# Writing out the last turn of a recommendation kernel: the last gathered rows in a pack of their own, layer 2 ahead of them, and four blocks of dot products moved by the engines instead of by DMA

## The chip, the cores and the metric

The kernel runs on one core of a Trainium2 chip. The metric is the device time of one execution in microseconds (us); lower is better. A NeuronCore has five engines that run their own instruction streams and meet only at semaphores: TensorE (PE, matrix products), VectorE (DVE), ScalarE (ACT), GpSimd (POOL) and SyncE (SP, here only a queue that issues DMAs). ACT and POOL issue DMAs too.

## The reference

For each of 2048 samples: look up 26 embedding rows of 128 numbers, add the dense row as vector 0, take all dot products of the 27 vectors with each other (351 pairs), and feed them with the dense row to a network of three layers.

```python
e = jnp.stack([tbl_0[ids[:, 0]], ..., tbl_25[ids[:, 25]]], axis=1)
combined = jnp.concatenate([dense_features[:, None, :], sparse_features], axis=1)
interactions = jnp.einsum('bfd,bgd->bfg', combined, combined)      # 27 x 27 a sample
iu0, iu1 = np.triu_indices(F + 1, k=1)                             # the 351 pairs f < g
z = jnp.concatenate([dense_features, interactions[:, iu0, iu1]], axis=1)
h = jnp.concatenate([z, r_dense_features], axis=1)                 # 607 features
h = jnp.maximum(h @ W_top1 + b_top1, 0.0)                          # 512
h = jnp.maximum(h @ W_top2 + b_top2, 0.0)                          # 256
y = h @ W_top3                                                     # 1
```

## The kernel before

The batch is cut into 8 turns (0 to 7) of 256 samples; a turn has two halves b = 0 and 1 of 128 samples. In each turn:

- **Vectors.** Ten small tables are looked up on PE: a one-hot matrix made on DVE, times the table (L336, L337), moved to `vecT` by ACT (L708). The other 16 vectors come by indirect DMAs that POOL issues, 16 a half (L304), each fetching 128 rows of one table into `rows[b]`. PE transposes them in packs of four (`transpose`, L352) into PSUM; ACT (L721) or DVE (L542) moves a pack to `vecT`.
- **Gram.** `gram(turn, b)` makes the dot products of all 27 vectors, two samples a matmul, 32 + 32 matmuls in the PSUM tile `psT` (r = 0) and as many in `psG` (r = 1) (L374). A matmul's result stands in four groups of 32 partitions; ACT moves groups q = 0, 1 and DVE q = 2, 3 to the SBUF tile `gsb` (L729, L512), 27 partitions x 432 elements a move.
- **Spread.** In `gsb` a partition is a vector f and a column a vector g. Layer 1 wants many pairs on the partitions. So the columns are taken in nine triples (g = 3t, 3t + 1, 3t + 2), and the `HEIGHT[t]` partitions f below them are put at partition `OFFSET[t]` of `terms` by one DMA each (`spread_triple`, L215). SP issues them, nine a half. `terms` has 3 such columns of pairs and the dense column.
- **Layers, one turn late.** ACT rounds `terms` to `terms_high` (L749), DVE makes the rest, `terms_low` (L586), PE multiplies (layer 1: L392, L393, L397; layer 2: L408 to L410; layer 3: L420), ACT and DVE make `h1_high` and `h1_low`.

The order on each engine is written out by hand. Turns 1 to 7 run in one hardware loop on PE (L452), with layers 1 to 3 of the turn before between the parts of the turn. ACT, DVE and SP already have turn 7 written out. After turn 7 its own layers remain, with nothing beside them: the dense column's share of layer 1 for all four chunks (L480 to L482), 28 matmuls whose result is thrown away (`WARM`, L488, into `psT`), and then the pairs' share (L494, L495, L499), layer 2 and layer 3. In this last spread SP issues triples 5, 8, 7, ACT 6, 4 and POOL 0 to 3. ACT waits for all nine and rounds the pairs of half 1 (L758).

The lines in which the last part of turn 7 hangs together on PE:

```python
pe.wait_ge(scalar_gram, TURNS * 4); pe.wait_ge(vector_gram, TURNS * 4)
for n in range(WARM): pe.matmul(psT[:, n % 2, 0:SPAN], ...)
pe.wait_ge(high_ready, TURNS * 2 + 1)
```

Of the kernel before, what the change touches and what calls it, by code (L numbers as in the profile page):

```python
# [4 lines left out]
P = 128  # L5
D = 128
BATCH = 2048
TURNS = 8
# [22 lines left out]

QUADS = 4
# [14 lines left out]
assert BIAS_ROW < P  # L47
# [18 lines left out]
def build(nc, dense_t, gather_ids, lookup_ids, gather_tables, lookup_tables, w_terms, w2, b2, w3, out):  # L66
# [4 lines left out]
    with ExitStack() as ctx:  # L71
# [47 lines left out]
        psT = psum("psT", [P, 2, 512])  # L119
        psG = psum("psG", [P, 2, 512])  # L120
# [5 lines left out]
        ids_in = [sem(f"ids_in{n}") for n in range(2)]  # L126
        dense_in = sem("dense_in")
# [35 lines left out]
        SPREAD = 16 * TRIPLES  # L163


        ACT_TRIPLES, POOL_TRIPLES, SP_TRIPLES = [6, 4], [0, 1, 2, 3], [5, 8, 7]
# [10 lines left out]
        def pack_moved(turn, b, k):  # L177

            if k in V_PACKS[b]:
                each = [len(v) for v in V_PACKS]  # L180
                return vector_packs, turn * sum(each) + b * each[0] + V_PACKS[b].index(k) + 1
            each = [len(s) for s in S_PACKS]
            return scalar_packs, turn * sum(each) + b * each[0] + S_PACKS[b].index(k) + 1

# [27 lines left out]
        def spread_triple(queue, b, t, done=None):  # L212

            flat = "p j s -> p (j s)"
            queue.dma_start(terms[OFFSET[t]:OFFSET[t] + HEIGHT[t], b, 0:COLS, :].rearrange(flat),  # L215
                            gsb[ROWS * b:ROWS * b + HEIGHT[t], COLS * t:COLS * (t + 1), :].rearrange(flat))\
                 .then_inc(spread_in[b] if done is None else done, 16)

        @block.sync
        def _(sp):  # L220
# [11 lines left out]
            def spread(turn, b, triples=range(TRIPLES)):  # L232
# [5 lines left out]
                for t in triples:  # L238
                    spread_triple(sp, b, t)
# [18 lines left out]
            def ids_and_spreads(turn, more):  # L258
# [7 lines left out]
                spread(turn, 1, range(TRIPLES) if more else SP_TRIPLES)  # L266
# [18 lines left out]
        def _(pool):  # L285
# [9 lines left out]
            for turn in range(TURNS):  # L295
                if turn == 1:
                    pool.wait_ge(idx_in[1], 16)
                for b in range(2):
                    for s, table in enumerate(gather_tables):
# [7 lines left out]
                        ).then_inc(gathered[b][k], 16)  # L307
# [3 lines left out]
            for t in POOL_TRIPLES:  # L311
                spread_triple(pool, 1, t, pool_spread_in)

        @block.tensor
        def _(pe):
# [24 lines left out]
            def transpose(turn, b, k, first=False):  # L340
                pe.wait_ge(gathered[b][k], (turn + 1) * (16 * pack_slots(k)))
# [9 lines left out]
                for s in range(pack_slots(k)):  # L351
# [100 lines left out]
            with pe.Fori(1, TURNS) as turn:  # L452
# [17 lines left out]


            last_turn = TURNS - 1
            pe.wait_ge(high_ready, TURNS * 2)
            pe.wait_ge(low_ready, TURNS * 2)
# [10 lines left out]
            pe.wait_ge(scalar_gram, TURNS * 4)  # L485
            pe.wait_ge(vector_gram, TURNS * 4)
# [21 lines left out]
        def move_gram(move, b, r, q):  # L508
# [3 lines left out]
            return move(gsb[ROWS * b:ROWS * b + VECTORS, :, at:at + PAIRS].rearrange("f v (h g) -> f v h g", h=2),  # L512
                        gram_banks(r)[ROWS * q:ROWS * q + VECTORS, :, 0:IN_BANK * 2 * VECTORS]
                        .rearrange("f h (g w) -> f w h g", w=2 * VECTORS)[:, y:y + VECTORS, :, :])

        def pack_places(b, k):
            n = pack_slots(k)
# [4 lines left out]
        def _(dve):  # L522
# [17 lines left out]
            def pack(turn, b, k):  # L540
                dve.wait_ge(pack_ready, turn * (2 * PACKS) + b * PACKS + k + 1)
                dve.tensor_copy(*pack_places(b, k)).then_inc(vector_packs, 1)  # L542

            def gram(turn, b, r, first=False):
# [4 lines left out]
                for q in (2, 3):  # L549
                    last = move_gram(dve.tensor_copy, b, r, q)  # L550
                last.then_inc(vector_gram, 1)

# [27 lines left out]
            def low_last(first, end):  # L580
                dve.tensor_tensor(terms_low[:, 1, first:end, :], terms[:, 1, first:end, :],
                                  terms_high[:, 1, first:end, :].bitcast(fp32), ALU.subtract).then_inc(low_ready, 1)
# [15 lines left out]
            dve.memset(terms[P - 32:P, :, 0:COLS, :], 1.0).then_inc(bias_row_ready, 1)  # L598
# [20 lines left out]
            def one_turn(turn, more, first=False):  # L619
# [27 lines left out]
                if more:  # L647
                    make_onehot(turn + 1, 2)
                if not more:
                    low_terms(turn, 0)  # L650
                    dve.wait_ge(high_ready, TURNS * 2)
                    low_last(COLS, TERMS)
                for r in range(2):
                    gram(turn, 1, r)
# [5 lines left out]
            dve.wait_ge(high_ready, TURNS * 2 + 1)  # L660
            low_last(0, COLS)
# [4 lines left out]
        def _(act):  # L666
# [52 lines left out]
            def pack(turn, b, k, moved=scalar_packs):  # L719
                act.wait_ge(pack_ready, turn * (2 * PACKS) + b * PACKS + k + 1)  # L720
                act.activation(*pack_places(b, k), ACT.Copy).then_inc(moved, 1)  # L721

            def gram(turn, b, r, first=False):
# [4 lines left out]
                for q in (0, 1):  # L728
                    last = move_gram(lambda to, of: act.activation(to, of, ACT.Copy), b, r, q)  # L729
                last.then_inc(scalar_gram, 1)  # L730
                if first and r == 1:

                    act.wait_ge(vector_gram, 2 * b + 1)
                    for q in (2, 3):
                        last = move_gram(lambda to, of: act.activation(to, of, ACT.Copy), b, r, q)
                    last.then_inc(vector_gram, 1)

# [13 lines left out]
            def high_last_dense():  # L751

                act.activation(terms_high[:, 1, COLS, :], terms[:, 1, COLS, :], ACT.Copy).then_inc(high_ready, 1)

            def high_last_pairs():
                act.wait_ge(spread_in[1], TURNS * SPREAD - 16 * len(POOL_TRIPLES))
                act.wait_ge(pool_spread_in, 16 * len(POOL_TRIPLES))
# [191 lines left out]
```

## Time and profile before

| what | us |
|---|---|
| median of 3 runs (lowest, highest) | 351.18 (350.76, 351.68) |
| the profiled execution | 350.92 |
| its span, first to last instruction | 349.1 |
| PE busy | 333.3 (95%) |
| DVE busy | 264.2 (76%) |
| ACT busy | 196.5 (56%) |
| POOL busy | 245.8 (70%) |
| mean granted TensorE clock | 0.995 of full speed |

All times further down are us from the first instruction of the profiled execution. The busy shares are means over the whole span. The page's 40 slices show PE at 9 tenths in all but slices 1, 4, 5, 6, 39 and 40, and POOL at 7 tenths, which is a gather of 0.95 us in every 1.25 us, from slice 2 to slice 37. In the last two slices DVE stands at 2 and 1 tenths and ACT at 2.

### The profile page before, as it was taken

The numbers are of one execution on the slowest core, as the hardware profiler recorded it, in microseconds if no ns is written. First come the engines' busy times: TensorE is split into PE (matmuls) and PEld (weight loads), VectorE is DVE, ScalarE is ACT, GpSimd is POOL, SyncE is SP. The second block draws the span as 40 slices with busy tenths as digits, with TensorE's granted clock in tenths as the row PEclk, the third lists the DMA queues.
The fourth block names the chain that finished last, engine by engine and source line by source line (L and its number), as shares of the span: only waits on it lengthen the run. The fifth ranks groups of instructions, "written<-read, shape, count | busy, mean of one in ns | idle before, by whom it ended". The sixth has DMA issues, their size and how long they took to land.

```text
span 349.1 us, 10547 instructions
## 1 busy us (share of the span) xinstructions
PE 333.3 (95%) x4338; PEld 322.9 (92%) x4338; DVE 264.2 (76%) x221; ACT 196.5 (56%) x358; POOL 245.8 (70%) x267
## 2 busy tenths in 40 slices
PE   7998779999999999999999999999999999999986
PEld 7797779999999999999999999999899999999986
DVE  7999769996697867976698767968689666964421
ACT  4689968765347444565447544574537544473522
POOL 6777777777777777777777777777777777777020
PEclk9999989999999999999999999999999999999999
DMA  7996324352334333352333423342332523222100
GB/s 289 389 371 210 90 61 110 99 160 61 103 102 129 84 79 96 88 158 57 101 105 81 129 71 95 98 146 62 105 82 80 152 59 100 72 68 55 37 23 2
DMA packets 22509, 38.89 MB, mean 111 GB/s; under 512 B 6892, under 2 KB 11740, under 8 KB 22492
## 3 DMA queue, kind: packets, MB, share of 16 engines
q1 hardware_dynamic: 13762, 21.26, 19.2%
q0 software_dynamic: 8320, 16.83, 18.7%
q10 hardware_dynamic: 410, 0.59, 0.5%
q8 instruction: 9, 0.15, 0.2%
q14 instruction: 8, 0.07, 0.1%
HBM read 35.52 MB, written 0.01 MB: 102 GB/s over the span
## 4 chain that ended last, share of the span: by engine, by line
PE 41%; POOL 37%; issue 13%; DMA 4%; DVE 3%; ACT 1%; DVEq 0%; ACTq 0%; POOLq 0%
POOL rows L304 37%; PE psT L336 9%; PE psT L337 8%; PE psT L374 4%; PE psT L333 4%; PE psG L374 3%; DMA rows<-tbl,idx 3%; DVE onehot L534 2%; PE psM L392 2%; PE psM L397 2%; PE psM L393 2%; PE psT L352 1%; PE psG L352 1%; PE psM L408 1%; PE psM L410 1%
## 5 line engine op out<-in xcount | busy, mean ns | idle before, releaser
L304 POOL DMA_INDIRECT rows<-tbl,idx x256 | 242.9, 949 | 79.4 <-issue 75.9
L534 DVE TENSOR_TENSOR onehot<-psI,row_number 128x2048 fp32r<-128x2048 f32 x79 | 177.3, 2281 | 24.8 <-ACT psI L682 13.3
L336 PE MATMUL psT<-onehot,table_high 128*128 128x256 f32 x608 | 149.3, 287 | 2.6 <-issue 1.9
L337 PE MATMUL psT<-onehot,table_low 128*128 128x256 f32 x608 | 146.8, 283 | 0.0
L336 PEld LDWEIGHTS psT<-onehot,table_high 128*128 128x128 f32 x608 | 116.2, 191 | 4.6 <-issue 3.7
L337 PEld LDWEIGHTS psT<-onehot,table_low 128*128 128x128 f32 x608 | 116.4, 191 | 0.0
L708 ACT ACTIVATE vecT<-psT 128x256 f32<-128x256 f32 x80 | 51.0, 637 | 58.2 <-PE psT L337 51.0
L374 PE MATMUL psT<-vecT 128*59 128x54 f32 x1024 | 32.4, 224 | 2.6 <-ACT vecT L708 1.4
L374 PEld LDWEIGHTS psT<-vecT 128*59 128x59 f32 x1024 | 30.4, 139 | 4.8 <-issue 1.6
L374 PE MATMUL psG<-vecT 128*59 128x54 f32 x1024 | 30.5, 218 | 0.0
L729 ACT ACTIVATE gsb<-psT 27x432 f32<-27x432 f32 x32 | 16.7, 522 | 23.1 <-PE psT L374 19.8
L374 PEld LDWEIGHTS psG<-vecT 128*59 128x59 f32 x1024 | 29.1, 134 | 0.0
L392 PE MATMUL psM<-terms_high,w_high 128*128 128x256 f32 x112 | 28.6, 288 | 0.0
L393 PE MATMUL psM<-terms_high,w_low 128*128 128x256 f32 x112 | 27.9, 282 | 0.0
L512 DVE COPY gsb<-psT 27x432 f32<-27x432 f32 x32 | 19.4, 606 | 11.2 <-PE psT L374 7.9
L592 DVE SCALAR_TENSOR_TENSOR h_low<-psM,h_high 128x256 fp32r<-128x256 f32 x30 | 12.7, 422 | 17.6 <-ACT h_high L762 17.4
L762 ACT ACTIVATE h_high<-psM 128x256 fp32r<-128x256 f32 x30 | 11.5, 384 | 25.5 <-PE psM L397 23.3
L682 ACT ACTIVATE psI<-ids 128x512 f32<-128x512 int32 x35 | 23.4, 669 | 2.1 <-DMA ids<-lookup_ids 2.1
L729 ACT ACTIVATE gsb<-psG 27x432 f32<-27x432 f32 x32 | 16.7, 521 | 9.7 <-PE psG L374 9.5
L392 PEld LDWEIGHTS psM<-terms_high,w_high 128*128 128x128 f32 x112 | 21.3, 190 | 0.4
L721 ACT ACTIVATE vecT<-psG 128x512 f32<-128x512 f32 x32 | 21.3, 741 | 0.0
L393 PEld LDWEIGHTS psM<-terms_high,w_low 128*128 128x128 f32 x112 | 21.3, 190 | 0.0
(82 smaller groups left out, 389.9 us busy)
## 6 DMA issues: line engine op xcount, KB each, us to landing
ids<-lookup_ids SPq DMA_DIRECT2D x35, 256.0 KB
raw_table<-tbl SPq DMA_DIRECT2D x10, 512.0 KB, 10.9
rows<-tbl,idx POOLq DMA_INDIRECT x256, 2.5
raw_w<-w_terms SPq DMA_DIRECT2D x5, 256.0 KB, 15.4
terms<-dense_t SPq DMA_DIRECT2D x8, 128.0 KB
first_ids<-lookup_ids SPq DMA_DIRECT2D x1, 768.0 KB, 8.7
terms<-gsb SPq DMA_DIRECT2D x16, 39.0 KB
terms<-gsb SPq DMA_DIRECT2D x16, 36.0 KB
```

What stands on the lines that cost most here:

```text
L304: pool.indirect_dma_start(out=rows[b][:, s, :], out_offset=None, in_=table, in_offset=bass.IndirectOffsetOnAxis(ap=idx[:, 2 * turn + b, s: ...
L336: pe.matmul(o, table_high[u][:, k, :], hot, start=k == 0, stop=False)
L337: last = pe.matmul(o, table_low[u][:, k, :], hot, start=False, stop=k == BLOCKS - 1)
L374: last = pe.matmul(gram_banks(r)[64 * t:64 * t + PAIR_WIDE, h, g * 2 * VECTORS:(g + 1) * 2 * VECTORS], vecT[:, at:at + 2, :].rearrange("d ...
L392: pe.matmul(o, w1_high[:, j, w], terms_high[:, :, j, :], start=j == 0, stop=False)
L393: pe.matmul(o, w1_low[:, j, w], terms_high[:, :, j, :], start=False, stop=False)
L512: return move(gsb[ROWS * b:ROWS * b + VECTORS, :, at:at + PAIRS].rearrange("f v (h g) -> f v h g", h=2), gram_banks(r)[ROWS * q:ROWS * q + ...
L534: dve.tensor_tensor(onehot[u % HOTS][:, :, :], (psM[:, 0, 0:SPAN] if first and u == 0 else psI[n][:, u % 2, :]) .unsqueeze(1).to_broadcast ...
L682: act.activation(psI[q % 2][:, 0:n, :], ids[q % 2][:, 0:n, :], ACT.Copy).then_inc(ids_spread[q % 2], 1)
L708: act.activation(vecT[:, :, 1 + GATHERS + u], psT[:, u % 2, 0:SPAN], ACT.Copy)\
L721: act.activation(*pack_places(b, k), ACT.Copy).then_inc(moved, 1)
L729: last = move_gram(lambda to, of: act.activation(to, of, ACT.Copy), b, r, q)
```

## The change

Five things, all in turn 7 but the first.

1. **Places of the triples, in every turn.** The nine triples get new partitions in `terms`: triples 5 to 8 now begin at 96, 64, 32 and 0. Triple 7 is 23 instead of 24 high, the bias row goes to 127. Triple 0 (two rows) no longer has a place in one piece and goes as two DMAs of one row, to partitions 31 and 63. A spread is ten DMAs instead of nine.
2. **PE's last turn is written out** after the loop.
3. **The last gathered row of half 1** (`LAST_ROWS`, slot 15) has a semaphore of its own. Pack 3 of that half has three rows; the fourth is transposed alone into `psG` and moved by ACT. Both stand after the first half of layer 2's second chunk, so that 12 of layer 2's matmuls are ahead of them where 0 were.
4. **Only part of the last Gram goes through `gsb`.** In half 1 the moves to `gsb` take 15 x 240 elements a group instead of 27 x 432, and the spread has six DMAs (POOL three, SP two, ACT one). Triples 5 to 8 are copied straight from PSUM to `terms` by `move_straight`, eight copies on ACT and eight on DVE, 17 to 26 partitions x 96 elements each.
5. **Around these:** `psT` and `psG` become two halves of one tile `psTG`; the dense columns of both halves are rounded together; half 0's pairs are rounded between the two Gram moves; `store_y` of turn 6 comes later; the `WARM` matmuls wait for `straight`.

```diff
+LAST_ROWS = GATHERS - 1
-HEIGHT = [2, 5, 8, 11, 14, 17, 20, 24, 26]
-OFFSET = [sum(HEIGHT[:t]) for t in range(TRIPLES)]
-BIAS_ROW = sum(HEIGHT)
+HEIGHT = [2, 5, 8, 11, 14, 17, 20, 23, 26]
+OFFSET = [None, 26, 55, 84, 113, 96, 64, 32, 0]
+FIRST_ROWS = [31, 63]
+PIECES = [(0, f, 1, to) for f, to in enumerate(FIRST_ROWS)] + [(t, 0, HEIGHT[t], OFFSET[t]) for t in range(1, TRIPLES)]
+SMALL = 5
+BIAS_ROW = P - 1
...
-        ACT_TRIPLES, POOL_TRIPLES, SP_TRIPLES = [6, 4], [0, 1, 2, 3], [5, 8, 7]
+        ACT_PIECES, POOL_PIECES, SP_PIECES = [3], [2, 1, 0], [5, 4]
...
+            def transpose_last_rows(turn):
+                pe.wait_ge(scalar_gram, turn * 4 + 2)
+                pe.wait_ge(vector_gram, turn * 4 + 2)
+                pe.wait_ge(last_rows_in, 16)
+                pe.transpose(psG[:, 0, 0:P], rows[1][:, LAST_ROWS, :], ident[:, :]).then_inc(pack_ready, 1)
...
-            with pe.Fori(1, TURNS) as turn:
+            with pe.Fori(1, TURNS - 1) as turn:
...
+            transpose(last_turn, 1, 0)
+            transpose(last_turn, 1, 1)
+            layer2(last_turn - 1, 0, FIRST)
+            transpose(last_turn, 1, 2)
+            layer2(last_turn - 1, 0, SECOND)
+            layer2(last_turn - 1, 1, FIRST)
+            transpose(last_turn, 1, 3)
+            transpose_last_rows(last_turn)
+            layer2(last_turn - 1, 1, SECOND)
+            gram_ready_to_go(last_turn, 1)
+            pe.wait_ge(scalar_packs, TURNS * sum(len(s) for s in S_PACKS) + 1)
+            gram(last_turn, 1)
+            layer3(last_turn - 1)
...
-            pe.wait_ge(scalar_gram, TURNS * 4)
-            pe.wait_ge(vector_gram, TURNS * 4)
+            pe.wait_ge(straight, 2)
             for n in range(WARM):
...
+        def move_straight(move, t, q):
+            y = q % 2 * VECTORS + COLS * t
+            return move(terms[OFFSET[t]:OFFSET[t] + HEIGHT[t], 1, 0:COLS, ROWS * q:ROWS * (q + 1)]
+                        .rearrange("f v (h g) -> f v h g", h=4),
+                        psTG[ROWS * q:ROWS * q + HEIGHT[t], :, 0:IN_BANK * 2 * VECTORS]
+                        .rearrange("f h (g w) -> f w h g", w=2 * VECTORS)[:, y:y + COLS, :, :])
...
+            def gram_straight():
+                for t in range(SMALL, TRIPLES):
+                    for q in (0, 1):
+                        last = move_straight(copy, t, q)
+                last.then_inc(straight, 1)
...
-                for r in range(2):
-                    gram(turn, 1, r)
-                move_y(turn - 1)
-                if not more:
+                    high_last_dense()
+                    gram(turn, 1, 0, n=COLS * SMALL)
+                    high_last_pairs(0)
+                    gram(turn, 1, 1, n=COLS * SMALL)
                     act.wait_ge(scalar_gram, turn * 4 + 4)
                     act.wait_ge(vector_gram, turn * 4 + 4)
-                    for t in ACT_TRIPLES:
-                        spread_triple(act, 1, t)
-                store_y(turn - 1)
+                    for piece in ACT_PIECES:
+                        spread_piece(act, 1, piece)
+                    move_y(turn - 1)
+                    gram_straight()
...
-            high_last_pairs()
+            high_last_pairs(1)
+            store_y(last_turn - 1)
```

The instruction order shows three places. First PE at the last packs of turn 7, before; L352 is a transpose, L408 to L410 layer 2, L374 the Gram.

```order
L408 MATMUL psM<-h_high,w_high 128x256 [waits w2_low_ready,mlp_moved]
...
L352 MATMUL psT<-ident,rows 128x128 [waits scalar_packs]
L352 MATMUL psT<-ident,rows 128x128 x3
L344 ISA [waits gathered1_3]
L352 MATMUL psT<-ident,rows 128x128 [waits vector_packs]
L352 MATMUL psT<-ident,rows 128x128 x3
L402 REGISTER_ALU
L408 MATMUL psM<-h_high,w_high 128x256 [waits mlp_moved]
...
L374 MATMUL psT<-vecT 59x54 [waits vector_packs]
```

The same place on PE now, where the lines are L365 and L373 for the transposes, L428 to L430 for layer 2 and L394 for the Gram:

```order
L365 MATMUL psTG<-ident,rows 128x128 [waits scalar_packs,gathered1_2]
L365 MATMUL psTG<-ident,rows 128x128 x3
L428 MATMUL psM<-h_high,w_high 128x256 [waits mlp_moved]
...
L365 MATMUL psTG<-ident,rows 128x128 [waits vector_packs,gathered1_3]
L365 MATMUL psTG<-ident,rows 128x128 x2
L373 MATMUL psTG<-ident,rows 128x128 [waits last_rows_in,vector_gram,scalar_gram]
L428 MATMUL psM<-h_high,w_high 128x256 [waits mlp_moved]
...
L394 MATMUL psTG<-vecT 59x54 [waits vector_packs,scalar_packs]
```

Twelve layer 2 matmuls now stand between pack 2 and pack 3, and six behind the last row; before, all eighteen stood behind pack 3.

Second, ACT from the second Gram move of turn 7 on. Before:

```order
L729 ACTIVATE gsb<-psG 27x27x16 [waits gram_ready]
L729 ACTIVATE gsb<-psG 27x27x16
L773 ACTIVATE y<-psM 128x64 [waits y_stored,mlp_ready]
L215 DMA terms<-gsb 20x384 [waits vector_gram,scalar_gram]
L215 DMA terms<-gsb 14x384
L777 DMA y_out<-y 4x64 [waits mlp_moved]
L758 ACTIVATE terms_high<-terms 128x384 [waits pool_spread_in,spread_in1]
```

ACT now, L783 being every plain copy:

```order
L783 ACTIVATE gsb<-psTG 15x15x16 [waits gram_ready]
L783 ACTIVATE gsb<-psTG 15x15x16
L228 DMA terms<-gsb 8x384 [waits vector_gram,scalar_gram]
L849 ACTIVATE y<-psM 128x64 [waits y_stored,mlp_ready]
L783 ACTIVATE terms<-psTG 17x3x32 x2
L783 ACTIVATE terms<-psTG 20x3x32 x2
L783 ACTIVATE terms<-psTG 23x3x32 x2
L783 ACTIVATE terms<-psTG 26x3x32 x2
L834 ACTIVATE terms_high<-terms 128x384 [waits pool_spread_in,spread_in1,straight]
L853 DMA y_out<-y 4x64 [waits mlp_moved]
```

One DMA issue went, eight copies came in behind the one that is left and behind the copy of `y`, and the store of `y` went behind the rounding.

Third, PE from the dense share of the last layer 1 to its pairs' share, before:

```order
L480 MATMUL psM<-terms_high,w_high 128x256 [waits mlp_moved]
L481 MATMUL psM<-terms_high,w_low 128x256
L482 MATMUL psM<-terms_low,w_high 128x256
L488 MATMUL psT<-onehot,table_high 128x256 [waits vector_gram,scalar_gram]
L488 MATMUL psT<-onehot,table_high 128x256 x27
L494 MATMUL psM<-terms_high,w_high 128x256 [waits high_ready]
```

And now:

```order
L521 MATMUL psM<-terms_high,w_high 128x256 [waits mlp_moved]
L522 MATMUL psM<-terms_high,w_low 128x256
L523 MATMUL psM<-terms_low,w_high 128x256
L528 MATMUL psTG<-onehot,table_high 128x256 [waits straight]
L528 MATMUL psTG<-onehot,table_high 128x256 x27
L534 MATMUL psM<-terms_high,w_high 128x256 [waits high_ready]
```

The 28 matmuls keep their place and their number; what they wait for is no longer the last move to `gsb` but the last copy out of PSUM on both engines.

## Rows read from the trace of the kernel before

**Rows 1.** The gathers: line, engine, count, ns shortest/median/longest, first and last start.
```profile
L304 POOL DMA_INDIRECT rows<-tbl,idx x256: 941/946/1155, 3.0 to 322.7; - x128
```

**Rows 2.** The chain that ended last, 322 to 338 us: start us, us, what.
```profile
322.71 2.50 DMA rows<-tbl,idx
...
331.79 0.60 DVE gsb L512
332.41 0.62 DVE gsb L512
...
333.65 0.56 POOL terms L215
...
334.30 1.02 POOL terms L215 x2
335.32 2.28 DMA terms<-gsb
...
337.68 0.53 ACT terms_high L758
```

**Rows 3.** PE's timeline in turn 7: start us, us, instructions, [idle before <-releaser].
```profile
292.33 0.38 PE L336 MATMUL psT<-onehot,table_high 128*128 128x256 f32 x1 [0.29 <-issue]
...
324.46 0.60 PE L352 MATMUL psT<-ident,rows 128*128 128x128 f32 x4
325.33 0.65 PE L352 MATMUL psT<-ident,rows 128*128 128x128 f32 x4 [0.27 <-DMA rows<-tbl,idx]
325.74 0.36 PE L408 MATMUL psM<-h_high,w_high 128*128 128x256 f32 x1
...
328.07 1.94 PE L374 MATMUL psT<-vecT 128*59 128x54 f32 x64
329.84 1.90 PE L374 MATMUL psG<-vecT 128*59 128x54 f32 x64
```

**Rows 4.** PE's timeline behind turn 7.
```profile
333.49 0.28 PE L482 MATMUL psM<-terms_low,w_high 128*128 128x256 f32 x1
333.61 3.51 PE L488 MATMUL psT<-onehot,table_high 128*128 128x256 f32 x28
338.26 0.39 PE L494 MATMUL psM<-terms_high,w_high 128*128 128x256 f32 x1 [1.14 <-ACT terms_high L758]
```

**Rows 5.** DVE's timeline, the last pack of turn 7.
```profile
326.02 0.72 DVE L542 COPY vecT<-psT 128x512 f32<-128x512 f32 x1 [1.34 <-PE psT L352]
```

**Rows 6.** ACT's timeline, end of turn 7.
```profile
328.55 0.62 ACT L749 ACTIVATE terms_high<-terms 128x512 fp32r<-128x512 f32 x1
329.07 0.30 ACT L753 ACTIVATE terms_high<-terms 128x128 fp32r<-128x128 f32 x1
...
331.79 1.06 ACT L729 ACTIVATE gsb<-psG 27x432 f32<-27x432 f32 x2 [0.62 <-PE psG L374]
332.87 0.23 ACT L773 ACTIVATE y<-psM 128x64 f32<-128x64 f32 x1
333.11 1.66 ACTq L215 DMA_DIRECT2D terms<-gsb  x2
```

**Rows 7.** ACT's groups by shape: busy us, mean ns of one, idle before.
```profile
L729 ACT ACTIVATE gsb<-psG 27x432 f32<-27x432 f32 x32 | 16.7, 521 | 9.7 <-PE psG L374 9.5
L762 ACT ACTIVATE h_high<-psM 128x256 fp32r<-128x256 f32 x30 | 11.5, 384 | 25.5 <-PE psM L397 23.3 <-PE psM L499 2.1
...
L773 ACT ACTIVATE y<-psM 128x64 f32<-128x64 f32 x8 | 1.8, 224 | 0.6 <-PE psM L420 0.4
```

**Rows 8.** The spread's DMA issues by queue: ns, first and last start.
```profile
L215 SPq DMA_DIRECT2D terms<-gsb x138: 617/734/810, 48.0 to 334.6; - x138
```

**Rows 9.** Stretches: length, busy us (count) PE PEld DVE ACT POOL, granted clock, DMA, GB/s.
```profile
42.00:44.40 2.40, 1.30 (x11) 0.85 (x8) 1.23 (x1) 2.12 (x3) 1.89 (x2) 1.00 0.22 55
44.40:46.00 1.60, 0.66 (x4) 0.42 (x4) 1.40 (x2) 1.51 (x4) 1.18 (x2) 0.93 0.16 41
...
45.90:49.10 3.20, 2.77 (x56) 2.77 (x58) 2.12 (x1) 1.99 (x5) 2.59 (x3) 0.50 0.27 67
```

More of the change, by code:

```diff
@@ L183, in pack_moved, with slots_in_turn @@
             return scalar_packs, turn * sum(each) + b * each[0] + S_PACKS[b].index(k) + 1
+        def slots_in_turn(turn, b, k):
+            return pack_slots(k) - (isinstance(turn, int) and turn == TURNS - 1 and b * k == PACKS - 1)
         def pack_bank(b, k):
@@ L230, in load_dense, with spread @@
                   .then_inc(dense_in, 16)
-            def spread(turn, b, triples=range(TRIPLES)):
+            def spread(turn, b, pieces=range(len(PIECES))):
                 if turn == b == 0:
@@ L265, in ids_and_spreads @@
                     load_ids(turn + 1, 4)
-                spread(turn, 1, range(TRIPLES) if more else SP_TRIPLES)
+                spread(turn, 1, range(len(PIECES)) if more else SP_PIECES)
             def one_turn(turn, more):
@@ L648, in one_turn @@
                     make_onehot(turn + 1, 2)
+                else:
+                    low_last_dense()
+                for r in range(2):
+                    gram(turn, 1, r, n=VECTORS if more else COLS * SMALL)
                 if not more:
-                    low_terms(turn, 0)
-                    dve.wait_ge(high_ready, TURNS * 2)
-                    low_last(COLS, TERMS)
-                for r in range(2):
-                    gram(turn, 1, r)
+                    gram_straight()
             one_turn(1, True, True)
@@ L659, in _ @@
             one_turn(TURNS - 1, False)
-            dve.wait_ge(high_ready, TURNS * 2 + 1)
-            low_last(0, COLS)
+            for b in range(2):
+                low_last_pairs(b)
             for c in range(CHUNKS1):
@@ L720, in pack, with copy, gram @@
                 act.wait_ge(pack_ready, turn * (2 * PACKS) + b * PACKS + k + 1)
-                act.activation(*pack_places(b, k), ACT.Copy).then_inc(moved, 1)
-            def gram(turn, b, r, first=False):
+                act.activation(*pack_places(b, k, slots_in_turn(turn, b, k)), ACT.Copy).then_inc(moved, 1)
+            def copy(to, of):
+                return act.activation(to, of, ACT.Copy)
+            def gram(turn, b, r, first=False, n=VECTORS):
                 if r == 0 and not first:
@@ L728, in gram @@
                 for q in (0, 1):
-                    last = move_gram(lambda to, of: act.activation(to, of, ACT.Copy), b, r, q)
+                    last = move_gram(copy, b, r, q, n)
                 last.then_inc(scalar_gram, 1)
@@ L734, in gram, with gram_straight, move_last_rows @@
                     for q in (2, 3):
-                        last = move_gram(lambda to, of: act.activation(to, of, ACT.Copy), b, r, q)
+                        last = move_gram(copy, b, r, q)
                     last.then_inc(vector_gram, 1)
+            def gram_straight():
+                for t in range(SMALL, TRIPLES):
+                    for q in (0, 1):
+                        last = move_straight(copy, t, q)
+                last.then_inc(straight, 1)
+            def move_last_rows():
+                act.wait_ge(pack_ready, TURNS * (2 * PACKS) + 1)
+                act.activation(vecT[:, P:SPAN, 1 + LAST_ROWS], psG[:, 0, 0:P], ACT.Copy).then_inc(scalar_packs, 1)
             def weights_to_bank(j):
```

101 lines of the change are left out of this document (62 added, 39 removed).

## The prediction

> **What bounds the kernel now.** I read the gathers first. POOL issues 256 of them, from 3.0 to 322.7 us, each 0.946 us [rows 1]; that is (322.7 - 3.0) / 255 = 1.254 us from one to the next, busy plus 0.3 us of issue, and the pace never breaks. Nothing in turns 0 to 7 can end the kernel earlier than the last gather starts. The change leaves POOL's stream of gathers as it is. So the whole question is what happens from 322.71 to the end of the span at 349.1, 26.4 us.
>
> The chain of waits gives that tail in order [rows 2]: the last gather lands at 325.21; PE transposes it at 325.33 after an idle 0.27, does 18 matmuls of layer 2, and begins the Gram at 328.07 and its second half at 329.84 [rows 3]; both engines move it to `gsb`, DVE being last at 332.41 + 0.62 = 333.03; POOL issues four spread DMAs, the last at 335.32, which takes 2.28 to land (337.60); ACT rounds at 337.68 for 0.53; PE starts the pairs' share of layer 1 at 338.26. From there to 349.1 (10.84 us) nothing is changed but the place of one small store, so the term to find is the new start of that layer 1.
>
> PE's own queue has a second path to the same point, and the reader should look at it twice. The throwaway matmuls run from 333.61 for 3.51 and PE is then idle 1.14 [rows 4]. They are 28 at 0.12 each, so 3.36 us pass before the next matmul can start: PE could have begun at 336.97. That path now has 338.26 - 336.97 = 1.29 us of slack.
>
> **The change part by part.**
>
> *PE's last turn written out.* At the start of turn 7 PE shows an idle 0.29 put to issue [rows 3], behind the loop's branch. The loop now ends there and the code runs on. I take 0.3 off; bounds are 0 and 0.3, and as the packs below no longer wait for the last gather, it reaches the Gram. In the written-out code the register instructions before waits go too; no gap is seen at them, so nothing.
>
> *Last row alone, layer 2 ahead.* Pack 2's four transposes started at 324.46 and, since four go from 325.33 to 325.74, took 0.41; PE could go on at 324.87 and did so at 325.33. 0.46 goes, less about 0.1 for one more change between transposes and layer 2: 0.36. The three rows before the last land 1.25 us ahead of it, and the last one at 325.21, before PE comes to them (324.87 - 0.30 + 12 x 0.12 + 0.1 = 326.1), so no wait is left. What is late next is the move of that pack: DVE began 0.69 after the first transpose of its pack and took 0.72 [rows 3, 5]; with three of four columns about 0.6, so 1.3 us after pack 3 begins. PE has there 4 transposes and 6 matmuls, 0.41 + 0.72 + 0.1 = 1.23. These balance, and ACT's one column is shorter. Together with the first part the Gram starts 0.66 earlier, at 327.41; bounds are 0 (the packs or the fetch of new code hold it) and 0.8.
>
> *Shorter moves to `gsb`.* ACT's moves from PSUM lie on a line: 64 elements 224 ns, 256 elements 384 ns, that is 171 ns + 0.833 ns an element, which gives 531 for 432, and 521 was measured [rows 7]. 240 elements are 371 ns. DVE's two took 0.60 and 0.62 [rows 2]; I take 0.40 each for 240, by 1.05 ns an element less than at 432, bounded by 0.34 (in proportion) and 0.6. So 0.41 off the pair, and all moves to `gsb` are done at 333.03 - 0.66 - 0.41 = 331.96.
>
> *Six spread DMAs instead of nine.* POOL started 0.62 after the moves ended and the last of four began 1.67 after the first; the last of three begins 0.65 + 0.51 = 1.16 after. It lands at 331.96 + 0.62 + 1.16 + 2.28 = 336.02. SP has two at about 0.73 [rows 8], ACT one, both landing sooner. ACT could round from 336.10 to 336.63, where it was 337.68 to 338.21: 1.58 us earlier. If this were all, layer 1 would start at 336.68. A one-row DMA is a shape that no row shows; its neighbours in `terms<-gsb` take 617 to 810 ns to issue whatever their height, so I put it at nothing either way, and 0.2 at most.
>
> *The straight copies, and who waits for them.* ACT runs, in this order: the DMA issue, `y`, eight copies. The issue of two took 1.66 [rows 6], one is 0.83; it began 0.08 after the moves ended. So: 331.96 + 0.08 + 0.83 = 332.87, `y` with gaps 0.25 to 333.12, then eight copies of 96 elements. By the line one is 171 + 80 = 251 ns. Are they overlapped? The two rounding instructions at 328.55 and 329.07 are (0.52 apart, 0.62 long), the two Gram moves are not: 1.06 for 2 x 0.521 [rows 6, 7]. The copies are made like the Gram moves: from another group of 32 partitions each time. I take 0.265 each, 2.12 together, done at 335.24. Bounds: 8 x 0.15 = 1.2 (overlapped) and 8 x 0.384 = 3.1 (each as dear as 256 elements). DVE does its eight from 331.98 with no DMA issue and no `y` before them, so it is done first, unless a copy there costs over 0.4.
>
> ACT itself has room: its last DMA to wait for is in at 336.02. But PE's throwaway matmuls now wait for the copies as well, because they overwrite the PSUM that the copies read. PE has the dense share done at about 333.77 - 0.66 = 333.1, sits idle until 335.30 (2.2 us), and only then runs 28 matmuls of 0.12: 3.36, to 338.66. The pairs' share is behind them in PE's queue. It starts at 338.66 where it started at 338.26: **0.40 later**, though the terms are ready 2 us before that.
>
> The Trainium skill, page "ScalarE: Activation LUTs", section "What ACT_TABLE_LOAD costs", says that an ACTIVATE without pointer operands takes 186 ns + 0.833 ns an element and that back-to-back ones overlap by about 93 ns. The slope is that of rows 7. The overlap is not in the Gram moves of rows 6. With it the eight copies would take 8 x 173 ns = 1.38 us instead of 2.12 and layer 1 would start 0.3 earlier than before instead of 0.4 later.
>
> *In the other turns.* A spread has one DMA more, 0.73 us of SP [rows 8]. In turn 7 the rounding of half 0, which needs that spread, ran at 328.55 [rows 6]; one issue more would put it at 329.3, and it now stands behind a Gram move that ends after 330, so it is hidden. In earlier turns the rounding comes a turn later. If the cover were gone, 0.7 once; POOL's pace would hide it anyway until the last turn. Rounding both dense columns is shorter than what stood there (0.62 + 0.30). `store_y` of 0.55 stands behind the rounding, in ACT's wait for layer 1.
>
> *Sum.* 350.92 + 0.40 = 351.3 for the profiled execution, whose own time is 0.26 under the median of three, 351.18; the same shift there gives 351.6. I say 351.4.
>
> **The rivals.**
>
> 1. *The clock falls in the new idle stretch* (slower). PE now stands idle 2.2 us before its last 15 us, all of which is PE-bound. The trace has one fall of the granted clock: from 42.0 to 46.0 PE was busy 1.30 + 0.66 of 4.0 us, and then the clock was 0.50 (1.2 GHz instead of 2.4) in the whole stretch 45.9 to 49.1 [rows 9]. PE work at half speed for those 3.2 us and a little beside them costs some 1.7 us. That gives 351.3 + 1.7 = 353.0. For it: the stretch would be as idle as that one. Against it: what ran in 42 to 46 were short transposes, here there are dense matmuls on both sides, and the idle 1.14 at 337.1 [rows 4] did no harm.
> 2. *The copies overlap* or are cheaper. With 1.2 instead of 2.12 layer 1 starts at 337.7, 0.5 earlier than before: 350.4.
> 3. *The Gram does not start earlier.* If fetching new code, or the packs, eat the 0.66, all behind it shifts: 350.92 + 0.40 + 0.66 = 352.0.
> 4. *The throwaway matmuls do not hold layer 1* (faster). Then it starts at 336.68: 350.92 - 1.58 = 349.3. It needs the copies to be done by 333.3, 0.2 us after `y`; in ACT's written order I see no way but an error in my reading of the wait.
>
> **How the numbers follow.** Forecast 0.44, rival 1 0.26, rival 2 0.13, rival 3 0.10, rival 4 0.04, other 0.03. The bounds of the copies alone give -0.5 to +1.4 around before, rival 1 adds up to 2.1: the range is 350.2 to 353.2. A difference of 0.3% is 1.05 us, about what a measurement can tell from none. Faster by that: rival 4 and a part of what is left, 0.07. Slower by that: rival 1, and half of rival 3, 0.32. The rest, 0.61, is within.
>
> **What would show it.** Right: the Gram at about 327.4; the last spread DMA landing near 336.0 and ACT's rounding ended near 336.6; PE idle about 2.2 us before the 28 matmuls with ACT's copy as what ended it; the pairs' share directly behind them, with no idle, near 338.7. Wrong: an idle gap of PE between the 28 matmuls and the pairs' share; ACT copies that start under 0.25 us apart; a granted clock under 1.00 after 333; a Gram that starts at 328.0 or later.

## The result: 351.6 us, and two kinds of execution

| | before | after |
|---|---|---|
| median (lowest to highest), 20 runs each | 350.77 (350.39 to 351.68) | 351.60 (350.59 to 353.85) |
| ratio, 95% interval | | 1.0031 (1.0020 to 1.0042) |
| the profiled execution, its span | 350.92, 349.1 | 352.55, 350.7 |

The change makes the kernel slower by 0.3%, and the times fall into two groups: 13 of 20 executions at 350.59 to 351.88 (median 351.41, 0.64 over before) and 7 at 352.55 to 353.85 (median 353.01). No execution of the kernel before is above 351.68 (of 67 more that ran beside the experiments, two are at 352.08 and 352.37, with the clock at full speed). The profiled one is of the second group. Against the kernel before as timed beside it, the median is 0.83 higher.

PE's timeline of the changed kernel, behind the packs of turn 7; the columns are those of [rows 3, 4], L394 is the Gram, L521 to L523 the dense share, L528 the throwaway matmuls, L534 the pairs' share:

```profile
326.33 0.27 PE L373 MATMUL psTG<-ident,rows 128*128 128x128 f32 x1
...
327.34 3.68 PE L394 MATMUL psTG<-vecT 128*59 128x54 f32 x128
...
332.33 0.28 PE L523 MATMUL psM<-terms_low,w_high 128*128 128x256 f32 x1
333.06 0.39 PE L521 MATMUL psM<-terms_high,w_high 128*128 128x256 f32 x1 [0.45 <-ACT y L849]
...
333.40 0.28 PE L523 MATMUL psM<-terms_low,w_high 128*128 128x256 f32 x1
335.08 5.11 PE L528 MATMUL psTG<-onehot,table_high 128*128 128x256 f32 x28 [1.41 <-ACT terms L783]
340.04 0.28 PE L534 MATMUL psM<-terms_high,w_high 128*128 128x256 f32 x1
```

The Gram starts at 327.34 (328.07 in [rows 3]). The 28 matmuls are released by ACT's last copy, start at 335.08 (333.61 in [rows 4]) and take 5.11 us where they took 3.51. The pairs' share follows with no idle, where [rows 4] had an idle 1.14. ACT's timeline says that its input was there before the 28 were half done:

```profile
331.05 0.73 ACT L783 ACTIVATE gsb<-psTG 15x240 f32<-15x240 f32 x2 [0.39 <-PE psTG L394]
331.96 0.71 ACTq L228 DMA_DIRECT2D terms<-gsb  x1
332.78 0.22 ACT L849 ACTIVATE y<-psM 128x64 f32<-128x64 f32 x1 [0.99 <-DVE gsb L552]
333.03 2.00 ACT L783 ACTIVATE terms<-psTG 17x96 f32<-17x96 f32 x8
335.42 0.52 ACT L834 ACTIVATE terms_high<-terms 128x384 fp32r<-128x384 f32 x1 [0.39 <-DMA terms<-gsb]
335.45 0.55 ACTq L853 DMA_DIRECT2D y_out<-y  x1
341.29 0.38 ACT L838 ACTIVATE h_high<-psM 128x256 fp32r<-128x256 f32 x1 [5.35 <-PE psM L539]
```

The rounding of the pairs ends at 335.42 + 0.52 = 335.94, 2.3 us earlier than in [rows 2], and ACT then idles 5.35 us, as PE starts layer 1 only at 340.04. Why the 28 took longer stands in the stretches (length, busy us of PE, PEld, DVE, ACT, POOL, granted clock, DMA share, GB/s):

```profile
333.70:335.00 1.30, 0.00 (x0) 0.00 (x0) 0.81 (x3) 1.24 (x6) 0.48 (x2) 1.00 0.18 35
335.50:338.50 3.00, 3.00 (x16) 3.00 (x16) 0.56 (x1) 0.45 (x1) 0.00 (x0) 0.50 0.02 6
338.60:342.00 3.40, 3.40 (x31) 3.40 (x30) 0.29 (x1) 0.38 (x1) 0.00 (x0) 1.00 0.00 0
```

From 335.5 to 338.5 the granted clock is 0.50, 1.2 GHz, under a PE that is never idle. It fell right behind a stretch in which PE had idled 0.45 and 1.41 us. The clock's mean over the whole execution, which every execution has, agrees with the two groups: 0.989 to 0.995 in all seven of the upper one, 0.995 to 1.00 in the lower. The fall in the profiled execution lasted about 3.4 us (granted 0.69 from 334 to 337 and 0.80 from 337 to 341), which lowers that mean by 0.005, and an execution can have one already in its first 60 us, as in [rows 9].

### The profile page after: what moved, and what is told of

Read it like the earlier page. It is cut to its first block, busy times and chain, and to the rows that moved or that the text cites. A ratio compares the mean times of both kernels' runs of the same rounds, so it can differ in the third digit from the quotient of the medians.

```text
span 350.7 us, 10566 instructions
## 1 busy us (share of the span) xinstructions
PE 335.0 (96%) x4338; PEld 324.2 (92%) x4338; DVE 265.3 (76%) x229; ACT 198.0 (56%) x367; POOL 245.6 (70%) x266
## 4 chain that ended last, share of the span: by engine, by line
PE 46%; POOL 32%; issue 11%; DMA 4%; SPq 4%; ACT 2%; DVE 0%; ACTq 0%; POOLq 0%
POOL rows L317 31%; PE psTG L349 9%; PE psTG L350 9%; PE psTG L394 7%; PE psTG L346 4%; SPq L228 4%; PE psTG L365 4%; DMA rows<-tbl,idx 3%; PE psM L412 2%; PE psM L417 2%; PE psM L413 2%; PE psTG L528 1%; PE psTG L459 1%; PE psM L428 1%; PE psM L430 1%
## 5 line engine op out<-in xcount | busy, mean ns | idle before, releaser
L349 PE MATMUL psTG<-onehot,table_high 128*128 128x256 f32 x608 | 149.1, 287 | 2.5 <-issue 1.5
L350 PE MATMUL psTG<-onehot,table_low 128*128 128x256 f32 x608 | 146.7, 283 | 0.0
L349 PEld LDWEIGHTS psTG<-onehot,table_high 128*128 128x128 f32 x608 | 116.3, 191 | 4.1 <-issue 3.0
L350 PEld LDWEIGHTS psTG<-onehot,table_low 128*128 128x128 f32 x608 | 116.4, 191 | 0.0
L767 ACT ACTIVATE vecT<-psTG 128x256 f32<-128x256 f32 x80 | 51.0, 637 | 59.2 <-PE psTG L350 53.2
L394 PEld LDWEIGHTS psTG<-vecT 128*59 128x59 f32 x2048 | 57.0, 134 | 4.9 <-issue 2.0
L394 PE MATMUL psTG<-vecT 128*59 128x54 f32 x2048 | 59.0, 218 | 2.4 <-ACT vecT L767 1.4
L783 ACT ACTIVATE gsb<-psTG 27x432 f32<-27x432 f32 (+1 forms) x68 | 34.8, 512 | 30.9 <-PE psTG L394 27.2
L552 DVE COPY gsb<-psTG 27x432 f32<-27x432 f32 (+1 forms) x60 | 35.5, 592 | 14.0 <-PE psTG L394 13.1
L365 PE MATMUL psTG<-ident,rows 128*128 128x128 f32 x255 | 35.2, 275 | 4.6 <-DMA rows<-tbl,idx 2.6
L365 PEld LDWEIGHTS psTG<-ident,rows 128*128 128x128 f32 x255 | 28.3, 141 | 7.2 <-issue 5.3
L428 PE MATMUL psM<-h_high,w_high 128*128 128x256 f32 x64 | 19.4, 304 | 0.0
```

The source lines that it names most:

```text
L349: pe.matmul(o, table_high[u][:, k, :], hot, start=k == 0, stop=False)
L350: last = pe.matmul(o, table_low[u][:, k, :], hot, start=False, stop=k == BLOCKS - 1)
L394: last = pe.matmul(gram_banks(r)[64 * t:64 * t + PAIR_WIDE, h, g * 2 * VECTORS:(g + 1) * 2 * VECTORS], vecT[:, at:at + 2, :].rearrange("d ...
L552: return move(gsb[ROWS * b:ROWS * b + n, 0:n, at:at + PAIRS].rearrange("f v (h g) -> f v h g", h=2), gram_banks(r)[ROWS * q:ROWS * q + n, ...
L767: act.activation(vecT[:, :, 1 + GATHERS + u], psT[:, u % 2, 0:SPAN], ACT.Copy)\
L783: return act.activation(to, of, ACT.Copy)
```

## The experiments

Each kernel was timed in five rounds beside the kernel before on the same chip; the medians of before were 351.14 (runs 1 to 4), 351.23 (5 to 8) and 350.77 (9 to 11). "Without a fall" means the lower group of times, where there are two. Times of different chips are compared by what each kernel is over its own before.

### Runs 1 and 2: is it the idle stretch, and is it the wait?

Run 1 keeps the wait and fills the stretch:

```diff
+            for n in range(14):
+                pe.matmul(psI[n % 2][:, 1, :], table_high[0][:, n % BLOCKS, :], onehot[0][:, n % BLOCKS, :],
+                          start=False, stop=False)
             pe.wait_ge(straight, 2)
```

> The changed kernel with 14 more throwaway matmuls put ahead of the wait for the straight copies, added into an unused half of the banks psI (no start flag, never read), so that PE is not idle there; the wait and the 28 behind it stay. My theory has two terms: the 28 matmuls behind the copies hold layer 1 back by about 0.3 us in every execution, and in some executions the idle stretch of PE lets the clock fall, 1.7 us more. By it this kernel has the first term and not the second: pairs' share of layer 1 at about 338.4, no execution above 351.9, median 351.1, granted clock 1.00 after 334. Rival (the spread of the times, up to 353.85, has another cause such as DMA landings or memory): median 351.6 again, and about one execution in three above 352.4.

Measured: 351.30 (350.91 to 351.87, 11 runs), ratio 1.0006 (0.9997 to 1.0015), none in the upper group. Its stretches over the same place:

```profile
333.50:336.00 2.50, 2.44 (x20) 2.44 (x21) 1.49 (x5) 2.00 (x10) 1.10 (x3) 1.00 0.13 25
336.00:339.00 3.00, 3.00 (x27) 3.00 (x27) 0.56 (x1) 0.46 (x1) 0.00 (x0) 1.00 0.03 6
```

PE is busy and the clock stays at 1.00. If 7 in 20 executions fell anyway, eleven without one would come in 0.9% of cases (0.65 to the 11th power). The upper group is the clock, and the idle stretch brings it, in a share of the executions only: in the profiled executions of runs 4 and 8 PE idles as long, 0.45 and then 1.40 or 1.41 us, and the clock is 1.00 in the 3 us behind it.

Run 2 takes the wait away by moving the 28 matmuls to where nobody reads, so that nothing has to be waited for:

```diff
-            pe.wait_ge(straight, 2)
             for n in range(WARM):
-                pe.matmul(psT[:, n % 2, 0:SPAN], table_high[0][:, n % BLOCKS, :], onehot[0][:, n % BLOCKS, :],
-                          start=True, stop=True)
+                pe.matmul(psI[n % 2][:, 1, :], table_high[0][:, n % BLOCKS, :], onehot[0][:, n % BLOCKS, :],
+                          start=False, stop=False)
```

> The changed kernel with the 28 throwaway matmuls added into the unused half of psI, so that they don't wait for the straight copies. My theory: they start at about 333.6 directly behind the dense share, end at 336.9, and layer 1 follows there, where it began at 338.3 before and at 340.2 in the profiled execution of the changed kernel: 349.5 us, 1.3 under the kernel before, and no clock fall. Rival (the shorter spread itself gives nothing, the terms come in late): layer 1 idle until 338, 350.8 or more.

Measured: 349.79 (349.26 to 350.04, 5 runs), ratio 0.9961 (0.9947 to 0.9974). That is 1.5 us under run 1 on the same chip; the wait is gone, and with it the 14 matmuls that filled it. The start of the pairs' share moved by the same 1.51, run 1 above, run 2 below:

```profile
339.04 0.28 PE L537 MATMUL psM<-terms_high,w_high 128*128 128x256 f32 x1
```

```profile
337.53 0.28 PE L533 MATMUL psM<-terms_high,w_high 128*128 128x256 f32 x1
```

The rival, late terms, is out.

### Runs 8 and 6: how many throwaway matmuls

Run 8 is the changed kernel with `WARM = 8`, still behind the copies.

> The changed kernel with 8 throwaway matmuls instead of 28, still behind the copies. Theory (the 28 hold layer 1 back, at 0.12 us each): executions without a clock fall are 2.4 us faster than the changed kernel's 351.4, so 349.0 to 349.1; the clock falls in a good part of the executions as PE is as idle as there, and these are at 350.6 to 351. Rival (layer 1 waits for the terms, as it did before): 350.5 without a fall.

Measured: 349.59 (348.86 to 351.05, 12 runs), ratio 0.9963 (0.9950 to 0.9977); seven executions at 348.86 to 349.63, five at 350.19 to 351.05. The median of the seven, 349.46, is 1.77 under before on this chip, where the changed kernel's 351.41 was 0.64 over it: 2.41 for 20 matmuls, the 0.12 each that I expected. The rival is out: the 28 were the bound. The falls seem to be there too, as expected, since PE is as idle:

```profile
335.88 1.21 PE L528 MATMUL psTG<-onehot,table_high 128*128 128x256 f32 x8 [1.41 <-ACT terms L783]
```

The two groups part less cleanly here: four of the upper five have a mean clock of 0.990, and so has one of the lower, at 349.56.

Run 6 is run 2 with 20.

> The run with 28 throwaway matmuls free of the copies, with 20 of them. Theory: the rounding of the pairs ended 0.9 to 1.0 us before the 28 did, so eight fewer bring layer 1 forward by 0.9 until both meet: 348.9 us, 0.6% under the kernel before, no clock fall. Rival (PE's idle stretches grow enough for the clock to fall, or the spread is late): 349.8 or scattered up to 351.5.

Measured: 349.41 (348.97 to 350.01, 5 runs), ratio 0.9954 (0.9941 to 0.9967), nothing scattered. It is the fastest against its own before: 1.8 us. The 0.9 on run 2 that I expected is not to be told from these intervals (the ratios differ by 0.0007, 0.25 us); in the two traces it is there, from the Gram's start to the pairs' share 8.66 us here (327.65 to 336.31) and 9.53 in run 2 (328.00 to 337.53). In its trace the 20 end about when the rounding does (336.37 and 336.25), so fewer of them would gain little more there:

```profile
333.83 2.54 PE L527 MATMUL psI<-onehot,table_high 128*128 128x256 f32 x20
```

```profile
335.73 0.52 ACT L833 ACTIVATE terms_high<-terms 128x384 fp32r<-128x384 f32 x1 [0.39 <-DMA terms<-gsb]
```

### Runs 4, 3 and 7: the parts one at a time

Run 4 keeps the straight copies and the written-out turn, and puts the packs back:

```diff
             transpose(last_turn, 1, 2)
-            layer2(last_turn - 1, 0, SECOND)
-            layer2(last_turn - 1, 1, FIRST)
             transpose(last_turn, 1, 3)
-            transpose_last_rows(last_turn)
-            layer2(last_turn - 1, 1, SECOND)
+            layer2(last_turn - 1, 0, SECOND)
+            layer2(last_turn - 1, 1, range(CHUNKS1))
```

> The changed kernel with the packs as before (pack 3 with four rows, all of layer 2's second half behind it, no row alone); the written-out last turn and the straight copies stay. My theory: against the changed kernel the Gram comes 0.35 us later, all behind it too: 351.7 in executions without a clock fall, 353.4 with one, median about 352.0, slower than before by 0.9 to 1.3. Rival (the packs part gives nothing): the times of the changed kernel, median 351.6.

Measured: 352.38 (351.93 to 354.07, 8 runs), ratio 1.0048 (1.0030 to 1.0066); six at 351.93 to 352.50, two at 353.81 and 354.07. The packs part is worth more than the 0.35 I gave it: 1.02 against run 1, which ran on the same chip and has the new packs (352.32 without a fall, and 351.30), 0.54 if both this run and the changed kernel are taken over their own before (1.18 and 0.64). PE's timeline of this run shows why:

```profile
326.05 0.66 PE L365 MATMUL psTG<-ident,rows 128*128 128x128 f32 x4 [0.85 <-DMA rows<-tbl,idx]
```

PE waits 0.85 for the last gather here, where [rows 3] had 0.27. Executions differ in when the gathers end, so I count from the last gather that PE waits for in turn 6 (PE goes on at 285.72 here and at 285.30 in the kernel before). From there PE comes to pack 3 of turn 7 after 39.48 us here and 39.76 before, 0.28 earlier, as the turn is written out; the last gather starts after 37.70 here and 37.41 before, 0.29 later. These two make the 0.58 more of waiting. The 0.29 is no chance: it comes back in every profile with the turn written out and the old packs (runs 7 and 10), and the last section shows what holds the gather up. The packs part takes both out of PE's path.

Run 3 adds the packs part and the written-out turn to the kernel before, and nothing else; its diff is that of the change without `move_straight`, the pieces, `straight` and the reordering on ACT around them.

> The kernel before with only PE's written-out last turn, the last row alone and layer 2 ahead of it; Gram moves, nine DMAs and the wait of the throwaway matmuls as before. My theory: the Gram starts at 327.4 instead of 328.1 and everything behind it comes 0.65 us earlier, as no new wait is in the way: 350.1 us. Rival (the gain ahead of the Gram is lost again behind it): 350.8 us.

Measured: 351.28 (350.77 to 353.12, 12 runs), ratio 1.0015 (1.0001 to 1.0028). A miss: the rival held. The chain of its profiled execution (353.12) has the place, to be set beside [rows 2]:

```profile
335.00 3.34 DMA terms<-gsb
...
338.43 0.53 ACT terms_high L791
```

The Gram started 0.31 earlier than before (327.76), 0.64 if counted from turn 6, but the last spread DMA took 3.34 to land instead of 2.28. PE idled 2.21 and the clock fell:

```profile
336.80:339.00 2.20, 0.00 (x0) 0.00 (x0) 0.02 (x1) 0.52 (x1) 0.00 (x0) 1.00 0.01 1
339.20:342.20 3.00, 3.00 (x15) 3.00 (x16) 0.77 (x2) 0.38 (x1) 0.00 (x0) 0.50 0.00 0
```

What is new inside that DMA's time is one packet of PE's own code, which the DMA view of 335.0 to 338.0 shows here and not in the kernel before:

```profile
q8 instruction: 1, 0.02, 2.0%
```

Run 7 is the kernel before with the last turn written out and no more (`pe.Fori(1, TURNS - 1)` and the loop's body once again behind it).

> The kernel before with PE's last turn written out after the loop and nothing else. Theory: 0.3 or less ahead of the Gram, as the last gather is waited for again, so the Gram starts at 327.8 to 328.1; but the fetch of PE's code now falls at about 336 into the last spread, and the spread's last DMA lands up to 1 us late. 351.0 to 351.8, with some executions near 353 from the longer idle stretch of PE. Rival (writing out costs nothing): 350.8 to 351.0 and none above 352.

Measured: 353.30 (352.20 to 354.02, 6 runs), ratio 1.0060 (1.0045 to 1.0076): two at 352.2 and four at 353.2 to 354.0. Worse than I expected, and the Gram starts at 328.95, not at 327.8 to 328.1. In its profile (352.20) a code fetch started at 336.6, the last spread DMA took 2.70 to land, and the last gather started 0.90 later than in [rows 2]: 0.60 of that was there in turn 6 already, 0.30 came in turn 7, as in run 4.

### Runs 5 and 9: moving the code fetch

Both are run 3 with another number of throwaway matmuls at the very start of the program, which shifts all of PE's code against the 16 KB blocks in which it is fetched. Run 5 has `WARM_FIRST = 41` instead of 11.

> The kernel of the run with the packs part only, with 30 more throwaway matmuls at PE's very start, 60 instructions, so that the fetch of a 16 KB block of PE's code that fell at 335.9 into the last spread falls some 3.6 us earlier in PE's stream, before the spread's data move. Theory: the packs part gains about 0.5 ahead of the Gram, and lost it there because that fetch held up the spread's last DMA (3.34 us to landing instead of 2.28). Then: last spread DMA 2.3 to landing, 350.6 us median, no execution above 352. Rival (the landing varies or the traffic of the spread itself changed): landing over 3 us again, median 351.3, some executions at 353.

Measured: 352.18 (351.50 to 354.30, 12 runs), ratio 1.0032 (1.0016 to 1.0048). The 350.6 and "no execution above 352" did not come, and it fails as a test of the total time: 30 matmuls at the start put PE's turns 1.5 us later against the gathers, the Gram starts at 329.26. But the landing answers: the fetch was over (335.4 to 336.4) before the last DMA was issued, and that landed in 2.25 us:

```profile
336.51 2.25 DMA terms<-gsb
```

Run 9 has `WARM_FIRST = 1`.

> The kernel of the run with the packs part only, with 10 instead of 20 instructions' worth less at PE's very start: 1 throwaway matmul there instead of 11, 20 instructions fewer, so that the 16 KB fetch of PE's code that fell at 335.9 falls about 1.2 us later, behind the last spread's data. Theory: the spread's last DMA then takes 2.3 us to land instead of 3.3 and layer 1 starts up to 1 us sooner: 350.3 to 350.6 without a clock fall. Rival (the landing has nothing to do with the fetch): landing over 3 us and 351.2 again.

Measured: 350.21 (349.72 to 351.11, 12 runs), ratio 0.9985 (0.9974 to 0.9996), no fall. The fetch fell at 339.4, later than I had worked out, and clear of the spread:

```profile
329.03 1.93 PE L385 MATMUL psG<-vecT 128*59 128x54 f32 x64
...
337.39 0.39 PE L524 MATMUL psM<-terms_high,w_high 128*128 128x256 f32 x1 [1.06 <-ACT terms_high L791]
```

```profile
334.53 2.20 DMA terms<-gsb
```

So the packs part and the written-out turn gain 0.56 together, near the 0.65 of run 3's expectation, where the fetch doesn't meet the spread. Landing times with the fetch inside the last DMA's time are 3.34 and 2.70, without it 2.28, 2.25 and 2.20. That is five profiles, one of each kernel, so the link is likely and not shown; which of the 16 DMA engines the packets met on is not known.

### Runs 10 and 11: packs and loop where nothing behind the Gram holds

Run 10 is run 6 with the packs as in run 4; run 11 is run 10 with turn 7 back in PE's loop.

> The run with 20 throwaway matmuls free of the copies, with the packs as before: pack 3 with four rows, all 18 of layer 2's matmuls behind it, no row alone; PE's last turn still written out. It prices the packs part where nothing behind the Gram hides it. Theory from the run with the straight copies alone, which was 0.9 slower than the changed kernel without a clock fall: 350.3, 0.9 above the run with 20. Rival (the 0.36 of the prediction): 349.8.

> The run before this one in the list, with PE's last turn back in the loop. It prices the writing-out. Theory from the run that only writes the turn out, 352.2 without a clock fall against 351.2 before: the loop is 1.0 cheaper, so 349.3, as fast as the run with 20 matmuls and the new packs. Rival (the 0.3 of the prediction, writing out gains): 350.6.

Measured: run 10, 349.79 (349.44 to 350.33, 7 runs), ratio 0.9976 (0.9965 to 0.9987); run 11, 349.38 (349.18 to 349.96, 5 runs), ratio 0.9966 (0.9953 to 0.9979). Against run 6 (0.9954) the packs part is worth 0.0022 of 351, 0.8 us, by ratios whose intervals just touch. Run 11 against run 10 is 0.4 us for the loop, with intervals that overlap: by the times alone, writing out the turn gains nothing that shows.

The traces settle more, if each is counted from where PE goes on behind the last gather of turn 6. In us from there, in every profile in which PE waits for that gather:

| PE's turn 7 | packs | last gather of turn 7 starts | Gram starts |
|---|---|---|---|
| in the loop | old (before, run 11) | 37.41, 37.39 | 42.77, 42.68 |
| written out | old (runs 4, 7, 10) | 37.70, 37.71, 37.73 | 43.07, 43.05, 43.16 |
| written out | new (changed kernel, runs 1, 2, 3, 8, 9) | 37.69 to 37.72 | 42.09 to 42.13 |

With the old packs writing out costs 0.3 to 0.5, since PE waits for a last gather that now comes 0.3 later. With it in place the new packs gain 0.9 to 1.1. Together they gain 0.6 to 0.7. New packs with the turn in the loop were not run.

## Why the prediction was right, step by step

- **The start of layer 1, without a fall: right in mechanism, a little high.** I had the 28 matmuls at 335.30 and the pairs' share at 338.66. They start at 335.08, which makes 335.08 + 3.36 = 338.44 (in run 1, at full clock, the 28 took 3.35). Layer 1 did wait for them and not for the terms (runs 2 and 8).
- **The Gram 0.66 earlier:** right as a sum, wrong in both of its parts. It is 0.73 in the profiled execution (327.34), 0.64 to 0.68 counted from turn 6 in the six profiles with this code. But writing out was to gain 0.3 and costs 0.3 to 0.5 with the old packs, and the packs part gains 0.9 to 1.1 on top of it and not 0.36. That the errors cancel is luck.
- **"The change leaves POOL's stream of gathers as it is":** it doesn't. One gather of turn 7 takes 1.27 us, and the last one starts 0.3 later, counted from turn 6. It is what writing out costs with the old packs; with the new ones no wait for it is left, and PE's last wait for a gather is the one in turn 6.
- **Moves to `gsb` done at 331.96:** 331.89 (DVE's second, 331.47 + 0.42). **ACT's DMA issue 0.83:** 0.71.
- **Copies at 0.265 each, not overlapped:** 2.00 for eight, 0.25 each. Rival 2 is out, though the 0.25 stands at the very limit that I had given for it. The page's overlap of back-to-back ACTIVATEs, which the prediction cited from the Trainium skill, "ScalarE: Activation LUTs", section "What ACT_TABLE_LOAD costs", does not hold for these eight.
- **The last spread DMA in at 336.02:** 335.4; it took 1.8 us to land and not 2.28. That it is a DMA of one row, which I put at "nothing either way", need not be why: the DMA of 5 rows lands sooner too (1.8 against 2.1), and before, one of two rows took 2.2, more than one of 8 rows (2.0). The whole spread became lighter; no run parts the two.
- **PE idle 2.2 us:** 0.45 and 1.41. I had missed that the last dense chunk needs `y` moved out of its bank and that `y` now stands behind a DMA issue. It costs no time by itself; it parts the idle stretch.
- **Rival 1, the clock:** it came, at the price given (353.0 predicted, 353.01 the median of that group), in 7 of 20 executions where I gave it 0.26. So forecast and rival 1 are both true of this kernel, each in its share of executions. The median, 351.6, is that of the forecast's group, pulled up 0.2 by the other. I had one fall to go by, so how near the 0.26 comes is luck too.
- **The sum, +0.40:** by the medians it is 0.83, and 0.64 for the executions without a fall. The 351.4 came within 0.2 of 351.60 in part because I added to 350.92 and 351.18, and the kernel before has its median at 350.77: luck. By the profiles' own start of layer 1 the shift is 0.18, and 0.23 counted from turn 6; run 1, which has no falls, is 0.16 over its before. So 0.4 of the 0.64 is not explained. Gathers reach the end through turn 6 only, where PE goes on between 285.19 and 286.04 in eleven profiles; the profiled execution of the changed kernel is early in that (285.25) and may not be typical, but with one profile of each kernel that stays open.

## What to carry to other kernels

When a wait is moved to a later event, follow everything that stands behind the waiting instruction on its engine: here 28 matmuls that were to keep the clock up waited for copies, ate the 2 us that the copies had won, and left PE idle just before its longest run of work. Filler work should touch nothing that anyone waits for; moved to an unused half of a bank and cut to 20, it turns +0.3% into -0.46% (run 6, the version that beats both). And price a wait in the kernel in which it will stand, not by its idle time in the old one: PE's wait for the last gather was 0.27 in the kernel before and 0.85 and 0.92 once the turn was written out (runs 4 and 10). To compare profiles whose gathers end at different times, count from the last event that both waited for.

## What the runs showed of the hardware that I had not expected

**Code fetches.** PE's straight code is fetched in 16 KB packets; written out, turn 7 brings four more (13 packets on that queue instead of 9). Where one fell beside small DMAs that the end waits for, the last of them landed 0.4 and 1.1 us later than in the kernel before (runs 7 and 3), where it fell elsewhere no later (runs 5 and 9).

**A gather stretched by VectorE.** In the changed kernel one gather of turn 7 takes 1.27 us and not 0.95; VectorE's timeline and POOL's, over the same time:

```profile
307.42 1.28 DVE L645 TENSOR_TENSOR terms_low<-terms,terms_high 128x512 fp32r<-128x512 f32 x2
```

```profile
307.65 1.27 POOL L317 DMA_INDIRECT rows<-tbl,idx  x1 [0.30 <-issue]
309.22 0.95 POOL L317 DMA_INDIRECT rows<-tbl,idx  x1 [0.30 <-PE psTG L365]
```

In run 1 one takes 1.70 us, beside an instruction of the same kind:

```profile
71.98 1.70 POOL L317 DMA_INDIRECT rows<-tbl,idx  x1 [0.30 <-issue]
```

```profile
71.64 1.22 DVE L633 TENSOR_TENSOR w_low<-raw_w,w_high 128x1024 fp32r<-128x1024 f32 x1
```

The pair at 307.42 is two instructions of 0.68 us, so the first ends at 308.10; the one at 71.64 ends at 72.86. The gather that began in their time ends at 308.92 and at 73.68: in both cases 0.82 us behind the end of that VectorE instruction, however long before that end the gather had begun. A gather that starts just before the pair isn't stretched, as in the kernel before:

```profile
307.62 0.95 POOL L304 DMA_INDIRECT rows<-tbl,idx  x1 [0.30 <-issue]
```

```profile
307.80 1.28 DVE L586 TENSOR_TENSOR terms_low<-terms,terms_high 128x512 fp32r<-128x512 f32 x2
```

The Trainium skill, "SBUF — State Buffer", section "SBUF: two separate sides", says that GpSimd shares a port pair with VectorE, and that a GpSimd operation that reads SBUF is blocked while a VectorE instruction with two SBUF inputs holds it; the gather reads its row numbers from SBUF (`idx`), and these rows agree.

This is what holds up the last gather of the written-out turn. There VectorE's pair comes 0.3 to 0.4 us sooner against the gathers. In nine of the eleven profiles with the turn written out, a gather starts 0.14 to 0.26 us behind the pair's start and takes 1.25 to 1.35, and ends 1.49 to 1.51 behind the pair's start in all nine. In the kernel before, in run 11 (the turn in the loop) and in run 6 it starts 0.06 to 0.18 ahead of the pair and takes 0.94 or 0.95. Run 5, where PE is 1.5 us late, has no such hit in turn 7. Hits in earlier turns differ between executions and are a likely source of the 0.8 us by which the gathers' end in turn 6 wanders; no run tested that.
